# State-space scan on Trainium2: the skip and state terms enter the output sum as two identity products of 512 columns per chunk instead of eight of 128

## The chip, the core and the metric

The kernel runs on one core of one Trainium2 chip. The metric is the device time of one execution in microseconds (us). The core's engines work side by side and meet only at semaphores: PE (TensorE, matrix products), DVE (VectorE), ACT (ScalarE), POOL (GpSimd) and SP (SyncE, which here issues transfers). Each of them takes its own instructions in the order in which they are written.

## The reference, cut to what matters

The program is four blocks in a row, each of them followed by a layer norm and a residual: attention, a mixture of experts, a state-space layer (Mamba2) and a four-bit feed-forward layer. The change lies in the third. Of that, this is what matters:

```python
Y_diag = jnp.einsum('bcshn,bczhn,bhcsz,bczhp->bcshp', Cm, Bm, Lm, X)    # within a chunk of 128 tokens
...                                                                     # states: a recurrence over the chunks
Y_off = jnp.einsum('bcshn,bchpn,bhcs->bcshp', Cm, states, state_decay_out)
...
y_ssm = ssd_chunk_scan(x_in * dt[..., None], -dt, Bm, Cm, CHUNK)        # Y_diag + Y_off
Du = D[None, None, :, None] * x_in
yf = (y_ssm + Du).reshape(b, L, D_INNER)
out = jnp.einsum('bld,ed->ble', yf * jax.nn.silu(z + z_bias), out_proj_w)
```

There are 2048 tokens in 16 chunks of 128, 64 heads of 8 channels (512 channels), and 8 groups of 8 heads. The output of a chunk, 512 channels by 128 tokens, is the sum of three terms: the one within the chunk (`Y_diag`), the one from the state that the chunks before left (`Y_off`, "state term"), and the skip term `Du`.

## The kernel before

**Layout.** In `scan`, channels lie on the 128 partitions and tokens along the columns. A chunk's output is four blocks of 128 channels (`XT` is 4), and all four fit one bank of PE's accumulator: `Yd`, 128 partitions by 4 x 128 columns of f32. `xc` holds the inputs of the scan, each row of blocks 2048 tokens long; after its use as input, `xc[:, 0:4, chunk]` is overwritten by the skip term (DVE, L2169) and `xc[:, 4:8, chunk]` by the state term, a gain times `Yo` (DVE, L2186). Both are added to `Yd` by PE as products with the identity `g.ident`.

**Loops.** A chunk has 8 groups of heads, one per step s = 0 to 7, and four pairs of groups; pair m of a chunk fills block m of `Yd`. For each group, PE makes a difference matrix into one of two banks `D0` (`difference`, L2279, bf16), ACT takes its exponential into one of 6 buffers `EX` (L2244), and DVE multiplies it by the masked products `CBm` (L2180). When both groups of a pair are there, PE makes `within(pair, 0)` and, one step later, `within(pair, 1)`: 16 small products (L2330), in four column strips of the array. The first half of `within` starts with the identity products of this pair (L2324). When all four pairs of a chunk are done, DVE multiplies `Yd` into `z` (`combine`, L2162).

**Order on PE.** It is written out by hand (L2345 to L2367). In step s of chunk c, with n = 8c + s, PE issues `difference(n + 2)`, then a half of `within`, then one piece of the work for the next chunk: in step 0 the state sums `gathered` (L2302), in steps 1 and 2 the transposes (L2261, L2268), in steps 3 and 4 `from_state` (L2310, gives `Yo`), in steps 5 and 6 `products` (L2291, give `CBm` of the next chunk), in step 7 nothing. Pair 0 of chunk c falls to steps 3 and 4, pair 1 to 5 and 6, pair 2 to 7 and 0, pair 3 to 1 and 2 of the following chunk.

**Waits that matter.** `difference(n)` waits for the exponential of n - 2 (two banks). At pair 0, PE also waits for `comb` (DVE has read the former chunk's `Yd`), `dx_ready` (skip term) and `yo_used` (state term). ACT's exponential of n waits for `yd_done` of the pair that used its buffer, 6 groups before. After step 7, ACT copies the next chunk's `CBm` out (`products_out`, L2223) ahead of the next exponential, once PE's `products` of step 6 are done. In step 1, DVE makes the next state (`Ss` and `Sc`, L2147 and L2155), which ACT copies in step 2 (L2232) ahead of the exponential of step 3.

Of the kernel before, what the change touches and what calls it, by code (L numbers as in the profile page):

```python
# [1552 lines left out]
XT = DI // P  # L1553
# [486 lines left out]
def scan(nc, g, xc, z, decT, diff):  # L2040
# [3 lines left out]
    with ExitStack() as ctx:  # L2044
# [23 lines left out]
        Yo, Yd = pb("Yo", [P, XT, P]), pb("Yd", [P, XT, P])  # L2068
# [9 lines left out]
        def cols(c):  # L2078
            return slice(c * P, (c + 1) * P)

        with nc.Block() as block:
# [174 lines left out]
            def _(pe):  # L2256
# [57 lines left out]
                def within(pair, half):  # L2314
                    c, m = divmod(pair, 4)
                    if half == 0:
                        pe.wait_ge(m_ready, 2 * pair + 2)
                        if m == 0:
                            if c:
                                pe.wait_ge(comb, c)  # L2320
                            pe.wait_ge(dx_ready, c + 1)
                            pe.wait_ge(yo_used, c + 1)
                        for part in (m, XT + m):
                            pe.matmul(Yd[:, m, :], g.ident[:, :], xc[:, part, cols(c)], start=(part == m), stop=False,  # L2324
                                      skip_group_check=True)
                    for j in range(2 * half, 2 * half + 2):
                        for q in range(4):
                            n = 2 * pair + q // 2
                            w0 = (4 * m + q) * QW + WINDOW[j]
                            mm = pe.matmul(Yd[32 * q:32 * q + 32, m, :], Xm[:, c % 2, w0:w0 + 32],  # L2330
                                           EX[n % ER][:, 4 * (q % 2) + j, :], start=False, stop=(j == 3),
                                           skip_group_check=True)
                    if half:
                        mm.then_inc(yd_done, 1)
# [10 lines left out]
                for c in range(NC):  # L2345
                    more = c + 1 < NC
                    for s in range(SG):
                        n = c * SG + s
                        if n + 2 < NG8:
                            difference(n + 2)  # L2350
                        if s % 2 == 1 and n >= 3:
                            within((n - 3) // 2, 0)
                        if s % 2 == 0 and n >= 4:
                            within((n - 4) // 2, 1)
                        if s == 0 and more:
                            gathered(c)
                        if s == 1 and more:
                            turn_b(c + 1)
                        if s == 2 and more:
                            turn_x(c + 1)  # L2360
                        if s in (3, 4) and more:
                            from_state(c + 1, s - 3)
                        if s in (5, 6) and more:
                            products(c + 1, s - 5)
                within(NG8 // 2 - 2, 1)
                for half in range(2):
                    within(NG8 // 2 - 1, half)  # L2367
# [537 lines left out]
```

## Time and profile before

| what | value |
|---|---|
| median of 3 runs | 1413.68 us (1413.45 to 1414.91) |
| the profiled execution | 1413.97 us, of which its span is 1412.2 us |
| PE busy in the span | 1215.2 us (86%) |
| DVE, ACT busy in the span | 751.0 us (53%), 598.8 us (42%) |
| the scan | from about 777 to 1037 us of the span |
| one chunk of the scan | 15.73 us |

Between the profiled execution's time and its span lie 1.8 us in which no instruction is recorded. Busy time of PE is no measure of its peak, since matmuls overlap in the records: the time between the starts of two of them is what one costs. An f32 product is two passes, so one product is two matmul records. "Idle before" tells how long an engine stood and what released it; the waits on the chip can also be queued behind earlier instructions, so one reads them together with the order in which the engine's instructions are written.

### The profile page before, as it was taken

What the parts mean: (1) busy time and instruction counts of PE and PEld (TensorE: products, weight loads), DVE (VectorE), ACT (ScalarE), POOL (GpSimd) and SP (SyncE); (2) the same over time, 40 slices, a digit from 0 to 9 for tenths busy, and PEclk for the clock granted to TensorE, in tenths of its full rate; (3) what the DMA queues carried; (4) which work ended last, traced back from release to release, by engine and by line L of the source; (5) the groups of instructions that cost most, each with busy time, mean ns of one, the idle gap of its engine ahead of it and who ended that gap; (6) DMA issues with size and microseconds to landing.
All of it is one profiled execution on the core that took longest, in us unless ns stands there. A gap on an engine that the chain in (4) does not pass through costs nothing. (4 is left out here: it accounts for less than half of the span.)

```text
span 1412.2 us, 23565 instructions
## 1 busy us (share of the span) xinstructions
PE 1215.2 (86%) x8855; PEld 760.7 (54%) x8904; DVE 751.0 (53%) x1455; ACT 598.8 (42%) x984; POOL 209.9 (15%) x355
## 2 busy tenths in 40 slices
PE   6957799754999999468896799999989999999998
PEld 5834466442555666223342566666666455665557
DVE  5757867427321111268699687888766921111114
ACT  2436588423211222164687666677633311111112
POOL 5621273240260000223000101000100000000000
PEclk9979899775999999768998899999999999999999
DMA  4759445409510111320300211111152100000001
GB/s 149 229 180 216 107 107 117 97 4 342 205 60 19 45 45 45 111 89 10 56 1 1 51 45 38 38 44 46 36 139 63 53 0 0 0 1 1 0 0 60
DMA packets 100342, 100.71 MB, mean 71 GB/s; under 512 B 27998, under 2 KB 81790, under 8 KB 100238
## 3 DMA queue, kind: packets, MB, share of 16 engines
q1 hardware_dynamic: 97166, 94.93, 23.8%
q0 software_dynamic: 3072, 4.36, 1.2%
q8 instruction: 70, 1.15, 0.4%
q14 instruction: 34, 0.28, 0.1%
HBM read 69.58 MB, written 29.28 MB: 70 GB/s over the span
## 5 line engine op out<-in xcount | busy, mean ns | idle before, releaser
L2709 ACT ACTIVATE tl_gelu<-tl_G 128x512 f32<-128x512 f32 x64 | 38.2, 597 | 248.1 <-PE tl_U L2760 248.1
L2180 DVE SCALAR_TENSOR_TENSOR y<-y,sc_CBm 128x1024 f32<-128x1024 f32 x86 | 104.0, 1220 | 32.1 <-ACT y L2244 32.1
L2760 PE MATMUL tl_G<-tl_xT,tl_w1T 128*128 128x512 f32 x256 | 120.3, 592 | 0.0
L2760 PE MATMUL tl_U<-tl_xT,tl_w1T 128*128 128x512 f32 x256 | 120.3, 592 | 0.0
L2007 PE MATMUL si_B<-si_xnT,si_wT 128*128 128x512 f32 x256 | 115.4, 611 | 5.0 <-ACT ss_z L1938 4.4
L2279 PE MATMUL sc_D<-x 128*128 128x512 bf16 x208 | 66.4, 383 | 36.5 <-PEq L1651 14.3
L2562 DVE SCALAR_TENSOR_TENSOR ss_z<-tl_gelu,tl_U 128x512 f32<-128x512 f32 x32 | 22.0, 687 | 136.9 <-ACT tl_gelu L2709 136.9
L2244 ACT ACTIVATE y<-sc_D 128x1024 f32<-128x1024 f32 x86 | 86.4, 1029 | 7.4 <-PE sc_Yd L2330 6.6
L2007 PEld LDWEIGHTS si_B<-si_xnT,si_wT 128*128 128x128 f32 x256 | 49.4, 196 | 71.8 <-issue 60.4
L644 DVE TENSOR_REDUCE loc_nmax<-loc_psS 128x2 f32<-128x512 f32 (+1 forms) x128 | 79.6, 664 | 13.2 <-PE loc_psS L763 13.1
L1522 PE MATMUL ex_bank<-ex_wgu,ex_xnT 128*128 x184 | 82.9, 593 | 0.6 <-ACT ex_xnT L1407 0.6
L2760 PEld LDWEIGHTS tl_U<-tl_xT,tl_w1T 128*128 128x128 f32 x256 | 48.6, 190 | 61.2 <-issue 61.2
L1345 DVE TENSOR_TENSOR ex_xnT<-ex_silus,ex_bank 128x512 f32<-128x512 f32 x23 | 15.8, 687 | 109.4 <-ACT ex_silus L1422 109.4
L2760 PEld LDWEIGHTS tl_G<-tl_xT,tl_w1T 128*128 128x128 f32 x256 | 48.3, 190 | 39.4 <-issue 36.7
L736 ACT ACTIVATE loc_probs<-loc_psX 128x1024 f32<-128x1024 f32 x64 | 65.5, 1024 | 3.1 <-PE loc_psX L782 1.7
L728 ACT ACTIVATE qst<-loc_psM 32x512 bf16<-32x512 f32 x64 | 37.7, 589 | 57.2 <-PE loc_psM L772 56.7
L2777 PE MATMUL tl_O<-tl_w2T,tl_hid 128*128 128x256 f32 x256 | 60.6, 379 | 0.1
L2562 DVE SCALAR_TENSOR_TENSOR tl_hid<-tl_gelu,tl_U 128x512 f32<-128x512 f32 x32 | 21.9, 683 | 72.6 <-ACT tl_gelu L2709 72.6
L2180 DVE SCALAR_TENSOR_TENSOR sc_exm<-sc_exm,sc_CBm 128x1024 f32<-128x1024 f32 x42 | 50.8, 1220 | 14.4 <-ACT sc_exm L2244 14.4
L2777 PEld LDWEIGHTS tl_O<-tl_w2T,tl_hid 128*128 128x128 f32 x256 | 48.3, 190 | 18.8 <-issue 12.9
L2777 PE MATMUL tl_O<-tl_w2T,ss_z 128*128 128x256 f32 x256 | 58.0, 379 | 0.0
L2330 PE MATMUL sc_Yd<-y,sc_Xm 128*32 128x128 f32 x1376 | 55.0, 279 | 0.0
(368 smaller groups left out, 2358.4 us busy)
## 6 DMA issues: line engine op xcount, KB each, us to landing
ex_wgu<-in_L_ffn_gate_up_proj SPq DMA_DIRECT2D x8, 1024.0 KB, 13.8
qst<-rest_qk SPq DMA_DIRECT2D x30, 256.0 KB, 4.7
kst<-rest_qk SPq DMA_DIRECT2D x30, 256.0 KB, 4.7
rest_qk<-proj_parts SPq DMA_DIRECT2D x24, 256.0 KB, 3.2
vall<-rest_v SPq DMA_DIRECT2D x4, 1088.0 KB, 8.4
rest_v<-proj_vrow SPq DMA_DIRECT2D x16, 256.0 KB, 2.5
ex_wd<-in_L_ffn_down_proj SPq DMA_DIRECT2D x8, 512.0 KB, 12.3
sc_gain<-rest_rep SPq DMA_DIRECT2D x16, 256.0 KB, 3.3
```

What stands on the lines that cost most here:

```text
L644: dve.tensor_reduce(out=nmax[:, s, 2 * p:2 * p + 2], in_=psS[(2 * n + p) % 3][:, :, lo:hi], axis=AX.X, op=ALU.max, negate=True).then_inc(m ...
L736: act.activation(probs[:, n % 2, :, :, :], psX[:, :, :, :], ACT.Exp, scale=HD ** -0.5).then_inc(exp_done, 1)
L1522: mm = pe.matmul(banks[2 * v + half][:, :], xsT[:, v, c, :], wgu[:, bass.ds(e, 1), c, half * FI:(half + 1) * FI] .rearrange("p e n -> p (e ...
L2007: mm = pe.matmul(B[k % 4][:, :], wT[:, c, w0:w0 + P], xnT[:, c, q * 512:(q + 1) * 512], start=(c == 0), stop=(c == CT - 1))
L2180: dve.scalar_tensor_tensor(out=EX[n % ER], in0=EX[n % ER], scalar=1.0, in1=CBm[:, u, s % 2, s // 2, :].unsqueeze(1).to_broadcast([P, GV, P ...
L2244: act.activation(EX[n % ER].rearrange("p h n -> p (h n)"), D0[n % 2][:, :, :].rearrange("p a n -> p (a n)"), ACT.Exp).then_inc(exp_done, 1)
L2279: mm = pe.matmul(D0[n % 2][:, k, :], dl[:, c % 2, s, :], dm[:, n % DR, 4 * k:4 * k + 4, :], start=True, stop=True)
L2330: mm = pe.matmul(Yd[32 * q:32 * q + 32, m, :], Xm[:, c % 2, w0:w0 + 32], EX[n % ER][:, 4 * (q % 2) + j, :], start=False, stop=(j == 3), sk ...
L2562: dve.scalar_tensor_tensor(out=hid[q % 2][:, j, :], in0=gelu[:, n % 2, :], scalar=FP4_SCALE, in1=U[n % 2][:, :], op0=ALU.mult, op1=ALU.mul ...
L2709: act.activation(gelu[:, n % 2, :], G[n % 2][:, :], ACT.Gelu_apprx_tanh).then_inc(gelu_ready, 1)
L2760: mm = pe.matmul(bank[:, :], w1T[:, i, c, j * P:(j + 1) * P], xT[:, q % 2, c, :], start=(c == 0), stop=(c == CT - 1))
L2777: mm = pe.matmul(O[t % 2][:, 0:H], hid[q % 2][:, k, (j // 4) * P:(j // 4 + 1) * P], w2T[:, k, :], start=(k == 0), stop=(k == MT - 1))
```

## The change

At pair 0 of each chunk PE now issues two identity products of 512 columns: one adds the four blocks of the skip term, the other the four blocks of the state term. They write the whole bank `Yd`. At pairs 1, 2 and 3 no identity product is left. The waits stay where they were, and the first product of a chunk clears what was in the bank, as the first of each pair did before. Nothing on the other engines is changed.

```diff
                             pe.wait_ge(dx_ready, c + 1)
                             pe.wait_ge(yo_used, c + 1)
-                        for part in (m, XT + m):
-                            pe.matmul(Yd[:, m, :], g.ident[:, :], xc[:, part, cols(c)], start=(part == m), stop=False,
-                                      skip_group_check=True)
+                            for part in (0, XT):
+                                pe.matmul(Yd[:, :, :], g.ident[:, :], xc[:, part:part + XT, cols(c)],
+                                          start=(part == 0), stop=False, skip_group_check=True)
                     for j in range(2 * half, 2 * half + 2):
```

On PE, from pair 0 of a chunk to the last `products` of the next chunk (steps 3 to 6; `sc_Yd` is the sum, `sc_D` the differences, `sc_W` the products), there stood before:

```order
L2324 MATMUL sc_Yd<-ss_xc,ident 128x128 x2
L2330 MATMUL sc_Yd<-y,sc_Xm 32x128 x8
L2310 MATMUL sc_Yo<-ss_xc,sc_Sn 128x128 x2
L2279 MATMUL sc_D<-x 128x512 x2
L2330 MATMUL sc_Yd<-y,sc_Xm 32x128 x8
L2310 MATMUL sc_Yo<-ss_xc,sc_Sn 128x128 x2
L2279 MATMUL sc_D<-x 128x512 x2
L2324 MATMUL sc_Yd<-ss_xc,ident 128x128 x2
L2330 MATMUL sc_Yd<-y,sc_Xm 32x128 x8
L2291 MATMUL sc_W<-ss_xc 128x128 x4
```

The same place on PE, with the change:

```order
L2324 MATMUL sc_Yd<-ss_xc,ident 128x512 x2
L2330 MATMUL sc_Yd<-y,sc_Xm 32x128 x8
L2310 MATMUL sc_Yo<-ss_xc,sc_Sn 128x128 x2
L2279 MATMUL sc_D<-x 128x512 x2
L2330 MATMUL sc_Yd<-y,sc_Xm 32x128 x8
L2310 MATMUL sc_Yo<-ss_xc,sc_Sn 128x128 x2
L2279 MATMUL sc_D<-x 128x512 x2
L2330 MATMUL sc_Yd<-y,sc_Xm 32x128 x8
L2291 MATMUL sc_W<-ss_xc 128x128 x4
```

The two products at pair 0 are four times as wide, and the two at pair 1, ahead of `products`, are gone.

The end of the last chunk on PE, from its pair 0 to the end of the scan, before:

```order
L2324 MATMUL sc_Yd<-ss_xc,ident 128x128 x2
L2330 MATMUL sc_Yd<-y,sc_Xm 32x128 x8
L2279 MATMUL sc_D<-x 128x512 x2
L2330 MATMUL sc_Yd<-y,sc_Xm 32x128 x8
L2279 MATMUL sc_D<-x 128x512 x2
L2324 MATMUL sc_Yd<-ss_xc,ident 128x128 x2
L2330 MATMUL sc_Yd<-y,sc_Xm 32x128 x16
L2324 MATMUL sc_Yd<-ss_xc,ident 128x128 x2
L2330 MATMUL sc_Yd<-sc_exm,sc_Xm 32x128 x16
L2324 MATMUL sc_Yd<-ss_xc,ident 128x128 x2
L2330 MATMUL sc_Yd<-y,sc_Xm 32x128 x16
```

And with the change:

```order
L2324 MATMUL sc_Yd<-ss_xc,ident 128x512 x2
L2330 MATMUL sc_Yd<-y,sc_Xm 32x128 x8
L2279 MATMUL sc_D<-x 128x512 x2
L2330 MATMUL sc_Yd<-y,sc_Xm 32x128 x8
L2279 MATMUL sc_D<-x 128x512 x2
L2330 MATMUL sc_Yd<-y,sc_Xm 32x128 x16
L2330 MATMUL sc_Yd<-sc_exm,sc_Xm 32x128 x16
L2330 MATMUL sc_Yd<-y,sc_Xm 32x128 x16
```

Pair 3, the last of the program's scan, now begins with its own small products; no other engine's order differs.

## Rows read from the trace of the kernel before

**Rows 1.** The page, 40 equal slices of the span: PE's busy tenths.

```profile
PE   6957799754999999468896799999989999999998
```

**Rows 2.** Windows in chunk 10: us, each engine's busy us (instructions), PE clock.

```profile
942.98:945.21 2.23, 1.62 (x24) 1.09 (x23) 0.01 (x1) 2.12 (x4) 1.22 (x2) 1.00 0.02 6
...
945.21:951.00 5.79, 5.36 (x81) 3.52 (x83) 5.53 (x8) 3.80 (x6) 0.00 (x0) 1.00 0.17 50
951.00:958.71 7.71, 7.47 (x102) 5.27 (x105) 7.03 (x7) 4.87 (x7) 0.00 (x0) 1.00 0.19 46
```

**Rows 3.** Timeline, steps 0 to 3: start us, us, engine, line, [idle before <-releaser].

```profile
943.09 1.08 ACT L2223 ACTIVATE sc_CBm<-sc_W 128x512 f32<-128x512 f32 x2 [2.41 <-PE sc_W L2291]
...
944.06 1.95 ACT L2244 ACTIVATE y<-sc_D 128x1024 f32<-128x1024 f32 x2
945.20 1.23 DVE L2180 SCALAR_TENSOR_TENSOR y<-y,sc_CBm 128x1024 f32<-128x1024 f32 x1 [2.40 <-ACT y L2244]
...
945.24 0.59 PE L2279 MATMUL sc_D<-x 128*128 128x512 bf16 x2 [0.64 <-ACT y L2244]
...
946.94 1.22 DVE L2180 SCALAR_TENSOR_TENSOR y<-y,sc_CBm 128x1024 f32<-128x1024 f32 x1
...
948.98 0.85 ACT L2232 ACTIVATE sc_Sn<-sc_Sc 64x256 f32<-64x256 f32 x2 [1.42 <-DVE sc_Sc L2155]
...
949.86 1.02 ACT L2244 ACTIVATE sc_exm<-sc_D 128x1024 f32<-128x1024 f32 x1
...
951.03 0.59 PE L2279 MATMUL sc_D<-x 128*128 128x512 bf16 x2 [0.27 <-ACT sc_exm L2244]
```

**Rows 4.** Timeline, steps 3 to 7, and line L2223's waits (us, times).

```profile
951.46 0.61 PE L2324 MATMUL sc_Yd<-ss_xc,ident 128*128 128x128 f32 x4
...
951.99 0.64 PE L2330 MATMUL sc_Yd<-y,sc_Xm 128*32 128x128 f32 x16
...
954.76 0.59 PE L2279 MATMUL sc_D<-x 128*128 128x512 bf16 x2
...
955.20 0.61 PE L2324 MATMUL sc_Yd<-ss_xc,ident 128*128 128x128 f32 x4
...
955.73 0.64 PE L2330 MATMUL sc_Yd<-sc_exm,sc_Xm 128*32 128x128 f32 x16
...
958.83 1.08 ACT L2223 ACTIVATE sc_CBm<-sc_W 128x512 f32<-128x512 f32 x2 [2.41 <-PE sc_W L2291]
...
  PE sc_W L2291: 38.3, 16
```

**Rows 5.** Timeline of PE: step 2, without identity products; the feed-forward's 512-column f32 passes.

```profile
949.00 0.59 PE L2279 MATMUL sc_D<-x 128*128 128x512 bf16 x2
...
949.52 0.64 PE L2330 MATMUL sc_Yd<-y,sc_Xm 128*32 128x128 f32 x16
...
1301.23 1.88 PE L2760 MATMUL tl_G<-tl_xT,tl_w1T 128*128 128x512 f32 x4
1302.95 1.88 PE L2760 MATMUL tl_U<-tl_xT,tl_w1T 128*128 128x512 f32 x4
```

**Rows 6.** Timeline, the end of the last chunk.

```profile
1031.16 1.94 ACT L2244 ACTIVATE y<-sc_D 128x1024 f32<-128x1024 f32 x2 [1.36 <-PE sc_Yd L2330]
...
1032.22 2.36 DVE L2180 SCALAR_TENSOR_TENSOR y<-y,sc_CBm 128x1024 f32<-128x1024 f32 x2 [0.25 <-ACT y L2244]
...
1034.63 0.52 PEld L2324 LDWEIGHTS sc_Yd<-ss_xc,ident 128*128 128x128 f32 x4 [0.22 <-DVE y L2180]
...
1035.27 1.08 PE L2330 MATMUL sc_Yd<-y,sc_Xm 128*32 128x128 f32 x32
1036.49 0.69 DVE L2162 TENSOR_TENSOR ss_z<-ss_z,sc_Yd 128x512 f32<-128x512 f32 x1 [1.92 <-PE sc_Yd L2330]
```

**Rows 7.** The chain that ended last, its first piece; a window behind the scan.

```profile
1037.45 3.81 DMA tl_wT<-in_L_attn_out_proj_w
...
1040.00:1060.00 20.00, 18.69 (x77) 16.10 (x78) 13.77 (x44) 5.71 (x15) 0.00 (x0) 0.86 0.94 239
```

## The prediction

> **What bounds the kernel now.** I began with the page's 40 slices: the scan, about 777 to 1037 us, is slices 23 to 30, and PE is at 9 tenths or more in six of these eight [rows 1]. That share doesn't say whether PE sets the pace there, so I cut one chunk into stretches at the places where PE stands waiting. PE stands twice in a chunk, each time at `difference`, each time for an exponential of ACT: 0.64 us in step 0 and 0.27 us in step 3 [rows 3]. Between those places it issues without a wait that the rows show. So the chunk has two parts with different limits, and the reader should see them as a ring of 15.74 us, the time between two copies of `CBm` on ACT (943.09 and 958.83) [rows 3, 4].
>
> The first part runs from the end of PE's `products` in step 6 to the `difference` of step 3 in the next chunk. PE doesn't set it. ACT copies `CBm` at 943.09, having stood 2.41 us for PE's `products`; then come the exponentials at 944.06, and DVE's masked product at 945.20, for which DVE had stood 2.40 us; then the next masked product at 946.94 and, after the state update on DVE, ACT's copy of the state at 948.98, for which ACT stood 1.42 us; then the exponential at 949.86, and PE's `difference` at 951.03, released by it [rows 3]. Each link starts when the one before ends. PE's steps 0 to 2 lie beside that chain and reach its end 0.27 us early.
>
> The second part runs from that `difference` at 951.03 to the last of `products`, which releases ACT at 958.83: 7.80 us. Here PE is the chain: the stretch 951.00 to 958.71 is 7.71 us long, PE is busy for 7.47 of it with a few records missing, at a granted clock of 1.00, and ACT waits at the end of it [rows 2, 4]. That wait comes 16 times, 38.3 us in all or 2.4 us each, so every chunk ends like this one [rows 4]; the first of the 16 belongs to the start of the scan, and the other 15 close the 15 rounds in which there is a next chunk to prepare.
>
> What stands behind the scan starts when it ends: the first piece of the chain that ended last is a load that is issued at 1037.45, 0.3 us after the last product on DVE ends at 1037.18 [rows 6, 7]. A shift of the scan's end moves all of it.
>
> **The change, part by part.** First the cost of one narrow group, the four passes of 128 columns at one pair. In step 3, `difference` starts at 951.03 and the small products at 951.99, 0.96 us apart; at pair 1 it is 954.76 to 955.73, 0.97 us [rows 3, 4]. In step 2, where no identity products stand between the two, it is 949.00 to 949.52, 0.52 us [rows 5]. A narrow group costs PE 0.44 us. The turn from full to 32-column products is in both figures, so it stays and cancels.
>
> Then one wide group, four passes of 512 columns, f32, at full clock. The scan has none. The nearest rows are the feed-forward's products of the same width, type and pass count, which also load weights for each pass: four of them take 1302.95 - 1301.23 = 1.72 us from start to start [rows 5]. They differ in that the new operand is four runs of 128 columns, where the rows read one run. I take 1.72. The bounds of the unknown: below, the price of four instructions whatever their width, 0.44 us; above, twice the row, 3.44 us, if the broken-up read halves the rate. I take the middle row because it is four times the narrow group's 0.44 (1.76) to within 3%, so f32 passes here cost by columns.
>
> Now where each lies. **Pair 0** (step 3) goes from 0.44 to 1.72 us: +1.28, at the head of the part in which PE is the chain. **Pair 1** (step 5) loses 0.44 in the same part. **Pair 2** (step 7) loses 0.44 just behind that part and ahead of the 0.64 us wait in step 0: it costs and gains nothing, and that wait becomes 1.08. **Pair 3** (step 1) loses 0.44 ahead of the 0.27 us wait in step 3: that wait becomes 0.71. So PE's work per chunk is almost unchanged, 4 x 0.44 = 1.76 before and 1.72 now, but 0.84 us of it has moved from where PE waits to where others wait for PE. One round costs 1.28 - 0.44 = **+0.84 us**, and 15 rounds 12.6 us.
>
> Who is delayed behind pair 0: PE's own steps 3 and 4 by 1.28 us, so `yd_done` of pair 0, on which the exponential of group 6 waits, and after that DVE's masked products of groups 6 and 7. ACT has 2.41 us of waiting before the `CBm` copy and DVE 2.40 us before step 0, and both grow by 0.84 [rows 3]; a delay of 1.28 is covered. Without that cover it would add up to 1.28 per round. SP's loads of the next differences hang on `diff_done`, which comes at most 1.28 us later in a round that is 0.84 longer; none of PE's waits in these rows is for a load.
>
> **Last chunk.** There is nothing to prepare, and its end hangs on pair 0. ACT's last two exponentials start at 1031.16, released by PE's pair 0; they release DVE at 1032.22, and DVE's second masked product releases PE's pair 3 at 1034.63 [rows 6]. All three move by 1.28 us. Pair 3 then begins with its small products, which had to wait for the identity group until 1035.27: 0.64 us are saved there. Net +0.64 us.
>
> **The sum**: 12.6 + 0.64 = 13.2 us. The profiled execution took 1413.97 us (1412.2 of span and 1.8 around it), so it becomes 1427.2; the median of the runs shown is 0.3 lower, and I predict 1413.68 + 13.2 = **1426.9 us**. Some uncertainty stays behind the scan: between 1040 and 1060 us the granted clock is 0.86 on average, so part of that stretch ran at 1.2 GHz after PE stood still at the scan's end [rows 7]. It cost some 0.14 x 20 = 2.8 us of PE's time, and a shifted start can land better or worse by a part of that.
>
> **The rivals.** (1) *Wide passes are priced by instruction*. If four wide passes cost as little as four narrow ones, 0.44 us, pair 0 costs nothing more, pair 1's 0.44 is gained in 15 rounds, and the last chunk gains its 0.64: 1413.7 - 6.6 - 0.6 = 1406.5 us. It decides for faster once four wide passes take less than two narrow groups, 0.88 us or 0.22 each; the rows have 0.43 each, and no sign of a fixed part that large [rows 5]. The Trainium skill has a rule that leans this way: "TensorE: Matmul & The Clock Gate", section "Back-to-back issue gap", states for a stream of weight loads and products about 81 ns per product at 128 columns and 131 ns at 512. By that ratio, 1.62, a wide group would be an estimated 0.71 us and the time about 1411; the trace disagrees, with 1.72 us against 0.44, a ratio of 3.9.
>
> (2) *PE is the bound all the way round*. If the waits of 0.64 and 0.27 us were not a limit of the other engines but slack that PE's order recovers, only PE's total would count: 1.72 - 1.76 = -0.04 us in 16 chunks, 1413.0 us, no change. Against it: DVE and ACT stand 2.40 and 2.41 us in the same chunk, and the chain through them has no gap [rows 3].
>
> (3) *More than I forecast*: the four-run operand is read more slowly, or the clock falls in the longer waits. With twice the pass, 3.44 us, each chunk costs 1.72 more, 16 x 1.72 = 27.5 on top: 1454 us. A partial effect lies between. Against it: nothing in the rows shows such a read, for or against; the clock is 1.00 in all three stretches, waits included [rows 2], and PE's busy share falls little (a round of 16.57 instead of 15.73).
>
> **How the numbers follow.** The forecast has 0.84, rival (1) 0.04, (2) 0.06, (3) 0.06. Within the forecast, a reading error of 0.1 us per round is 1.5 us, and the clock behind the scan up to another 1.4: 1424 to 1430 us. That holds about 8 in 10 by itself, so the range needn't reach to the rivals. A measurement of this kernel can tell about 0.2%, 2.8 us, from no change. Faster is (1): 0.04; same is (2): 0.06; slower is the forecast and (3): 0.90.
>
> **What would show it.** Right: in the changed kernel's timeline, `difference` of step 3 to the small products is 2.24 us (0.52 + 1.72) and at step 5 0.52; step 3 to step 7 takes 8.55 us instead of 7.71, step 0 to step 3 stays at 5.79; PE's waits grow to about 1.08 and 0.71; `CBm` copies come every 16.57 us. Wrong: four wide passes that take other than 1.72 us; a stretch from step 0 to step 3 that shortens, which would mean PE had its part in that chain; a wait on PE inside steps 3 to 6, for `comb`, an exponential or a load, which would mean that the delay of pair 0 went round through another engine.

## The result, and the profile after

The change made the kernel slower. Its first four runs had a median of 1428.95 us (1427.43 to 1434.33) against 1413.57 for the kernel before, a ratio of 1.011 (95% interval 1.0091 to 1.0129); five more, taken later, had 1427.88 us (1427.09 to 1429.32) against 1413.71, a ratio of 1.0101 (1.0086 to 1.0116). The forecast was 1426.9, in a range of 1424 to 1430.

The windows of the changed kernel, cut at the same places of chunk 10 as [rows 2] (us, then busy us of PE, its weight loads, DVE, ACT and POOL, with instructions, then PE's clock, the DMA engines' share and GB/s):

```profile
950.67:952.90 2.23, 1.02 (x19) 0.49 (x18) 0.01 (x1) 2.11 (x4) 1.22 (x2) 1.00 0.02 6
952.90:958.69 5.79, 4.92 (x77) 2.92 (x78) 5.52 (x8) 3.80 (x6) 0.00 (x0) 1.00 0.16 50
958.69:967.23 8.54, 8.46 (x99) 4.83 (x101) 7.14 (x7) 4.88 (x7) 0.00 (x0) 1.00 0.17 41
```

The part from step 0 to step 3 is 5.79 us as before, though PE is busy for less of it (4.92 us, 5.36 before). The part from step 3 to step 7 has grown from 7.71 to 8.54. The clock is 1.00 in all three, as before.

The timeline of the same chunk, with the rows that answer [rows 3] and [rows 4] (start us, us, engine, line, and in brackets the idle time and what ended it):

```profile
950.79 1.09 ACT L2223 ACTIVATE sc_CBm<-sc_W 128x512 f32<-128x512 f32 x2 [1.96 <-PE sc_W L2291]
...
952.89 1.22 DVE L2180 SCALAR_TENSOR_TENSOR y<-y,sc_CBm 128x1024 f32<-128x1024 f32 x1 [2.65 <-ACT y L2244]
...
952.93 0.59 PE L2279 MATMUL sc_D<-x 128*128 128x512 bf16 x2 [1.08 <-ACT y L2244]
...
956.67 0.86 ACT L2232 ACTIVATE sc_Sn<-sc_Sc 64x256 f32<-64x256 f32 x2 [1.42 <-DVE sc_Sc L2155]
...
957.55 1.02 ACT L2244 ACTIVATE sc_exm<-sc_D 128x1024 f32<-128x1024 f32 x1
...
958.72 0.59 PE L2279 MATMUL sc_D<-x 128*128 128x512 bf16 x2 [0.72 <-ACT sc_exm L2244]
...
959.15 1.88 PE L2324 MATMUL sc_Yd<-ss_xc,ident 128*128 128x512 f32 x4
...
960.96 0.65 PE L2330 MATMUL sc_Yd<-y,sc_Xm 128*32 128x128 f32 x16
...
963.38 2.01 ACT L2244 ACTIVATE y<-sc_D 128x1024 f32<-128x1024 f32 x2 [1.33 <-PE sc_Yd L2330]
...
963.73 0.59 PE L2279 MATMUL sc_D<-x 128*128 128x512 bf16 x2
...
964.25 0.64 PE L2330 MATMUL sc_Yd<-sc_exm,sc_Xm 128*32 128x128 f32 x16
...
967.35 1.09 ACT L2223 ACTIVATE sc_CBm<-sc_W 128x512 f32<-128x512 f32 x2 [1.96 <-PE sc_W L2291]
```

Read it as a ring again. From `CBm` copy to `CBm` copy it is 16.56 us, 15.74 before. PE's two waits are 1.08 and 0.72 where they were 0.64 and 0.27: the identity work that stood ahead of them is gone, and PE waits for as long as it used to work there. From the `difference` of step 3 to the small products it is 960.96 - 958.72 = 2.24 us, 0.96 before, and at step 5 it is 964.25 - 963.73 = 0.52, 0.97 before.

The end of the last chunk, to be held against [rows 6]:

```profile
1044.25 1.94 ACT L2244 ACTIVATE y<-sc_D 128x1024 f32<-128x1024 f32 x2 [2.83 <-PE sc_Yd L2330]
...
1045.31 2.36 DVE L2180 SCALAR_TENSOR_TENSOR y<-y,sc_CBm 128x1024 f32<-128x1024 f32 x2 [1.52 <-ACT y L2244]
...
1047.72 1.08 PE L2330 MATMUL sc_Yd<-y,sc_Xm 128*32 128x128 f32 x32 [1.18 <-DVE y L2180]
1048.94 0.69 DVE L2162 TENSOR_TENSOR ss_z<-ss_z,sc_Yd 128x512 f32<-128x512 f32 x1 [1.27 <-PE sc_Yd L2330]
```

ACT now stands 2.83 us for pair 0 (1.36 before), DVE 1.52 for ACT (0.25), and pair 3's small products follow DVE at once. From the start of the last two exponentials to the start of the last product on DVE it is 4.69 us, and it was 5.33: the 0.64 us that pair 3 gives back.

The scan is counted here from the first weight load of PE's first `difference` (the record of the first product itself is missing in some of the traces) to the end of this last row. The start before, and after:

```profile
777.33 0.14 PEld L2279 LDWEIGHTS sc_D<-x 128*128 128x128 bf16 x2 [14.70 <-issue]
...
776.75 0.14 PEld L2279 LDWEIGHTS sc_D<-x 128*128 128x128 bf16 x2 [14.70 <-issue]
```

It ends at 1037.18 and 1049.63: 259.85 us before, 272.88 after, **13.03 us more**. In the second profile of the changed kernel (the first experiment below) it is 272.89. The two profiled executions differ by 13.5 us in all, so the rest lies outside the scan. PE's first product behind it stood 4.96 us for its load before, 6.64 after, and 5.01 in the second profile of the changed kernel:

```profile
1041.31 23.02 PE L2735 MATMUL tl_O<-tl_wT,ss_z 128*128 128x256 f32 x96 [4.96 <-DMA tl_wT<-in_L_attn_out_proj_w]
...
1055.44 6.92 PE L2735 MATMUL tl_O<-tl_wT,ss_z 128*128 128x256 f32 x24 [6.64 <-DMA tl_wT<-in_L_attn_out_proj_w]
...
1054.25 7.96 PE L2735 MATMUL tl_O<-tl_wT,ss_z 128*128 128x256 f32 x25 [5.01 <-DMA tl_wT<-in_L_attn_out_proj_w]
```

So the later load is no fixed part of what the change does. Over all eleven profiles of this document, with the same code outside the scan, the stretch ahead of it was 774.7 to 781.1 us long and the one behind it 374.4 to 377.0. A median of whole runs therefore tells less about the scan than one profile of it does, and below each run's round (one chunk of the scan) stands beside its time.

### The profile page after: what moved, and what is told of

Its sections match the earlier page's. It is cut to its first block and busy times, and to the rows that moved or that the text cites. A ratio compares the mean times of both kernels' runs of the same rounds, so it can differ in the third digit from the quotient of the medians.

```text
span 1425.7 us, 23181 instructions
## 1 busy us (share of the span) xinstructions
PE 1212.9 (85%) x8663; PEld 734.2 (51%) x8712; DVE 752.1 (53%) x1455; ACT 598.9 (42%) x984; POOL 210.2 (15%) x355
## 5 line engine op out<-in xcount | busy, mean ns | idle before, releaser
L644 DVE TENSOR_REDUCE loc_nmax<-loc_psS 128x2 f32<-128x512 f32 (+1 forms) x128 | 79.6, 663 | 13.7 <-PE loc_psS L763 13.5
## 6 DMA issues: line engine op xcount, KB each, us to landing
ex_wgu<-in_L_ffn_gate_up_proj SPq DMA_DIRECT2D x8, 1024.0 KB, 13.8
```

The costliest lines, as they stand in the source:

```text
L644: dve.tensor_reduce(out=nmax[:, s, 2 * p:2 * p + 2], in_=psS[(2 * n + p) % 3][:, :, lo:hi], axis=AX.X, op=ALU.max, negate=True).then_inc(m ...
```

## The experiments

Two theories are named in most of them. By **P** (place), PE's work between the `difference` of step 3 and the last of `products` in step 6 counts in full, and elsewhere it fills PE's waits. By **W** (width), it is the wide products that cost, by their width, their broken-up read or their write to the whole bank.

**The changed kernel again.** No edit.

> The changed kernel once more. Theory P (place: PE's work between the difference of step 3 and the last of the products in step 6 counts in full, other PE work of a chunk fills PE's waits): a round of the scan 16.56 us, of which step 3 to step 7 takes 8.54 and step 0 to step 3 stays at 5.79; 13 to 14 us over before, about 1427 us. What is open besides: its four runs so far lay 7 us apart, those of before 2.6. If that spread belongs to the scan, the scan of this profile will be another length than the last one's; if it belongs to the load and the clock behind the scan, the scan is the same to 0.6 us and the first output product behind it starts at another distance from the scan's end.

Measured: 1427.88 us; the scan is the same to 0.01 us, a round is 16.56 us. What differs between the two profiles is the load behind the scan, 6.64 and 5.01 us of waiting, and the stretch ahead of it. But both profiles are of short executions, 1427.43 and 1427.09 us. The one of 1434.33 left none, so it stays open where its 7 us lie.

**All eight narrow products at pair 0.**

```diff
-                            for part in (0, XT):
-                                pe.matmul(Yd[:, :, :], g.ident[:, :], xc[:, part:part + XT, cols(c)],
-                                          start=(part == 0), stop=False, skip_group_check=True)
+                            for i in range(XT):
+                                for part in (i, XT + i):
+                                    pe.matmul(Yd[:, i, :], g.ident[:, :], xc[:, part, cols(c)],
+                                              start=(part == 0), stop=False, skip_group_check=True)
```

> All eight products of 128 columns, unchanged, but all at pair 0. Theory P: pair 0 has 16 narrow passes, 1.76 us, in place of 4, so +1.32, pair 1 loses 0.44: +0.88 a round, +0.9 in the last chunk, 14.1 us over before: 1427.7 us, like the change. Rival W: as before, 1413.6 us, since no wide product is there.

Measured: 1428.31 us, ratio 1.0103 (1.0084 to 1.0122); a round is 16.63 us. The group on PE's timeline, behind the `difference` of step 3:

```profile
909.72 0.59 PE L2279 MATMUL sc_D<-x 128*128 128x512 bf16 x2 [0.72 <-ACT sc_exm L2244]
910.15 1.95 PE L2325 MATMUL sc_Yd<-ss_xc,ident 128*128 128x128 f32 x16
```

Sixteen narrow passes take 1.95 us to the end of the last, four wide ones 1.88. The loss is there with no wide product in the kernel: W falls as the cause.

**Two products of 256 columns at pair 0, two at pair 2.**

```diff
-                            for part in (0, XT):
-                                pe.matmul(Yd[:, :, :], g.ident[:, :], xc[:, part:part + XT, cols(c)],
-                                          start=(part == 0), stop=False, skip_group_check=True)
+                        if m % 2 == 0:
+                            for part in (m, XT + m):
+                                pe.matmul(Yd[:, m:m + 2, :], g.ident[:, :], xc[:, part:part + 2, cols(c)],
+                                          start=(part == m), stop=False, skip_group_check=True)
```

> Four products of 256 columns, two at pair 0 and two at pair 2: half of the widening, at places that leave steps 3 to 6 with as much identity work as before. Theory P: pair 0 goes from 0.44 to 0.86, pair 1 loses 0.44: -0.02 us a round, step 0's wait falls from 0.64 to about 0.2, 1413.2 us, no difference from before. Rival W (width costs): about half of the change's loss, 1420 us.

Measured: 1414.23 us over 12 runs, ratio 0.9997 (0.9986 to 1.0007); a round is 15.71 us. PE's timeline at pair 0, and the `difference` of step 0:

```profile
920.20 1.02 PE L2325 MATMUL sc_Yd<-ss_xc,ident 128*128 128x256 f32 x4
...
929.69 0.59 PE L2279 MATMUL sc_D<-x 128*128 128x512 bf16 x2 [0.22 <-ACT y L2244]
```

Half the number of products, twice the width, the same work in steps 3 to 6, and no difference. The wait in step 0 has fallen from 0.64 to 0.22: the work of pair 2 that was added there came out of it.

**A third wide product at pair 0.**

```diff
-                            for part in (0, XT):
+                            for part in (0, 0, XT):
```

> The changed kernel with the first wide product issued twice (the second overwrites the first): 6 wide passes at pair 0 instead of 4. Theory P: 0.86 us more in each chunk, all of it on the path: a round of 17.42 us, 15 x 0.86 + 0.86 = 13.8 us over the change: about 1442 us. If the delay of pair 0 began to be absorbed by waits of ACT and DVE, less; if it went round through another engine as well, more.

Measured: 1440.86 us, ratio 1.0186 (1.0165 to 1.0206), 13.0 over the 1427.88 of the changed kernel; a round is 17.42 us, as expected, and the scan is 286.66 us, 13.78 more than the changed kernel's, where 13.8 was expected.

```profile
914.60 2.74 PE L2324 MATMUL sc_Yd<-ss_xc,ident 128*128 128x512 f32 x6
```

The group grew from 1.88 to 2.74 us and the round from 16.56 to 17.42, both by 0.86. None of the added work at pair 0 is absorbed by a wait, and none of it is paid a second time by way of another engine.

**Both wide products at pair 2.** The bank is then cleared by the first small product of each column strip at pair 0.

```diff
                             if c:
                                 pe.wait_ge(comb, c)
+                        if m == 2:
                             pe.wait_ge(dx_ready, c + 1)
                             pe.wait_ge(yo_used, c + 1)
                             for part in (0, XT):
                                 pe.matmul(Yd[:, :, :], g.ident[:, :], xc[:, part:part + XT, cols(c)],
-                                          start=(part == 0), stop=False, skip_group_check=True)
+                                          start=False, stop=False, skip_group_check=True)
...
-                                           EX[n % ER][:, 4 * (q % 2) + j, :], start=False, stop=(j == 3),
+                                           EX[n % ER][:, 4 * (q % 2) + j, :], start=(m == 0 and j == 0), stop=(j == 3),
```

> The same two products of 512 columns, but at pair 2 (step 7), where PE stood waiting; the bank is cleared by the first small products of pair 0. Theory P: steps 3 to 6 lose both narrow groups of before, 7.71 - 0.88 = 6.83 us from step 3 to step 7; step 7 to step 0 grows from 2.23 to about 2.87, step 0 to step 3 shrinks to about 5.15 with a wait of 0.07 left on PE, a round is 14.85 us, and the time 15 x 0.88 + 0.5 = 13.7 under before: 1400 us. Rival W (the wide products are what costs, by their width, their broken-up read or their whole-bank write): as slow as the change, about 1427 us, wherever they stand. Rival Q (PE bound all the way round): no change against before, 1413 us.

Measured: 1406.14 us, ratio 0.9942 (0.9928 to 0.9957); a round is 15.14 us. The same two instructions that cost 13 us at pair 0 are part of a gain of 8 here. But theory P had said 14.85, and 1400 us. The windows of chunk 9 from step 3, step 7 and step 0 on:

```profile
933.57:940.68 7.11, 6.89 (x95) 4.08 (x96) 6.60 (x8) 4.70 (x7) 0.00 (x0) 1.00 0.21 49
940.68:943.51 2.83, 2.67 (x23) 1.25 (x22) 1.10 (x2) 2.71 (x4) 1.22 (x2) 1.00 0.04 10
943.51:948.70 5.19, 4.93 (x81) 2.90 (x78) 4.79 (x7) 3.20 (x6) 0.00 (x0) 1.00 0.16 53
```

Step 3 to step 7 is 7.11 us, not 6.83, and the other two parts, 2.83 and 5.19, are about as expected (2.87 and 5.15). The timeline of its steps 4 and 5:

```profile
935.47 0.66 ACT L2213 ACTIVATE sc_Xm<-sc_W 128x256 f32<-128x256 f32 x2 [0.61 <-DVE sc_Xd L2137]
...
936.01 1.03 ACT L2244 ACTIVATE sc_exm<-sc_D 128x1024 f32<-128x1024 f32 x1
...
937.16 0.13 PEld L2279 LDWEIGHTS sc_D<-x 128*128 128x128 bf16 x2 [0.29 <-issue]
```

PE's `difference` of step 5 waits for the exponential that starts at 936.01. That one is queued on ACT behind the copies of `Xm`, which had waited 0.61 us for DVE. The profile books the 0.29 us on PE's weight load, and as "issue"; what it is, one sees from the semaphore in the code (`exp_done`) and the end of the exponential at 937.04.

**The same, with ACT's copies of Xm one exponential later.**

```diff
-                        if s == 4 and c + 1 < NC:
+                        if s == 5 and c + 1 < NC:
                             turned_x(c + 1)
```

> wide_pair2 (both wide products at pair 2, step 7), and ACT makes its copies of Xm after the exponential of step 5 instead of after that of step 4. Its round with the old order was 15.14 us, not 14.85: PE stood 0.29 at the difference of step 5, since the exponential that releases it came behind ACT's copy of Xm, which had waited 0.61 for DVE. Theory P with that wait: it goes, step 3 to step 7 takes 6.83 instead of 7.12, a round 14.85 us, 15 x 0.29 = 4.4 us under wide_pair2 and about 12 under before: 1402 us. Rival: DVE's own chain in steps 2 to 5 is what is late, and not the order on ACT; then the wait only moves to another place, a round stays at 15.1 us, 1406 us.

Measured: 1399.94 us, ratio 0.9898 (0.9882 to 0.9915); a round is 14.85 us. On ACT the two exponentials now go first, and PE's `difference` of step 5 has no wait:

```profile
941.80 1.95 ACT L2244 ACTIVATE y<-sc_D 128x1024 f32<-128x1024 f32 x2
...
943.61 0.70 ACT L2213 ACTIVATE sc_Xm<-sc_W 128x256 f32<-128x256 f32 x2
...
944.87 0.59 PE L2279 MATMUL sc_D<-x 128*128 128x512 bf16 x2
```

Its scan starts and ends at these rows:

```profile
776.76 0.13 PEld L2279 LDWEIGHTS sc_D<-x 128*128 128x128 bf16 x2 [14.70 <-issue]
...
1022.51 0.69 DVE L2162 TENSOR_TENSOR ss_z<-ss_z,sc_Yd 128x512 f32<-128x512 f32 x1 [1.79 <-PE sc_Yd L2331]
```

It takes 246.44 us, 13.41 less than that of the kernel before, and 4.34 less than with the old order on ACT (250.78), where 4.4 was expected. It is the fastest version here, 14.2 us under the kernel before by the medians of the same chip.

**The kernel before, with that order on ACT alone.** The edit is the last one, made in the kernel before.

> The kernel before, with ACT's copies of Xm after the exponential of step 5 instead of after that of step 4, and nothing else. Theory P: in the kernel before PE reaches the difference of step 5 after that exponential is done, so the order on ACT costs nothing there: a round stays at 15.73 us, 1413.7 us. Rival (the order on ACT is a gain of its own, whatever PE does): 4 us under before, 1410 us.

Measured: 1414.12 us over 10 runs, ratio 1.0004 (0.9993 to 1.0014); a round is 15.73 us. The scan is 259.85 us in both. The order on ACT is worth 0.29 us a round only once PE reaches the `difference` of step 5 before that exponential is done, that is, once the identity work ahead of it is gone.

**Both wide products at pair 3.** As at pair 2, with `if m == 3`.

> Both wide products at pair 3 (step 1), where before PE had 0.27 us of waiting ahead of it and now has 0.71 with the narrow group gone. Theory P: step 0 to step 3 grows from 5.79 to 5.79 - 0.27 - 0.44 + 1.72 = 6.80 us, step 3 to step 7 falls to 7.12 as in wide_pair2, step 7 to step 0 stays at 2.23: a round of 16.15 us, +0.42 against before, 6 to 8 us over it: 1420 us. Place decides between +0.83, -0.59 and this. Rival W (the wide products cost wherever they stand): like one of the two others.

Measured: 1424.08 us, ratio 1.0066 (1.0049 to 1.0083); a round is 16.28 us, and the scan is 268.98 us, 9.13 more than before. The windows from step 0 and step 3 on, cut like those above:

```profile
934.07:940.69 6.62, 6.59 (x82) 3.73 (x83) 5.09 (x7) 4.43 (x7) 0.00 (x0) 1.00 0.13 41
940.69:948.12 7.43, 7.02 (x99) 4.11 (x97) 6.92 (x8) 4.17 (x6) 0.00 (x0) 1.00 0.19 47
```

The time lies where expected between the other places, though 4 us later than worked out. Step 0 to step 3 is 6.62 us, where 6.80 was expected, and PE is now busy nearly all through it. Step 3 to step 7 is 7.43 us, where 7.12 was expected. The rows for that:

```profile
940.44 0.69 DVE L2162 TENSOR_TENSOR ss_z<-ss_z,sc_Yd 128x512 f32<-128x512 f32 x1 [1.50 <-PE sc_Yd L2331]
...
942.18 0.68 DVE L2137 TENSOR_TENSOR sc_Xd<-sc_W,ss_decT 128x512 f32<-128x512 f32 x1
...
942.90 0.66 ACT L2213 ACTIVATE sc_Xm<-sc_W 128x256 f32<-128x256 f32 x2 [1.45 <-DVE sc_Xd L2137]
...
943.44 1.03 ACT L2244 ACTIVATE sc_exm<-sc_D 128x1024 f32<-128x1024 f32 x1
...
944.62 0.59 PE L2279 MATMUL sc_D<-x 128*128 128x512 bf16 x2 [0.41 <-ACT sc_exm L2244]
```

In step 2, DVE waits 1.50 us for pair 3 before it can combine the chunk (0.23 in the kernel before); after one masked product it makes `Xd`, for which ACT's copies of `Xm` wait 1.45 us, and behind these copies comes the exponential on which PE's `difference` of step 5 waits. This link was read from the trace and not tried by itself.

**No identity products.**

```diff
-                            for part in (0, XT):
-                                pe.matmul(Yd[:, :, :], g.ident[:, :], xc[:, part:part + XT, cols(c)],
-                                          start=(part == 0), stop=False, skip_group_check=True)
...
-                                           EX[n % ER][:, 4 * (q % 2) + j, :], start=False, stop=(j == 3),
+                                           EX[n % ER][:, 4 * (q % 2) + j, :], start=(m == 0 and j == 0), stop=(j == 3),
```

> All identity products are left out: the skip and state terms are computed but not added to the output. Theory P: PE saves 1.76 us of work in a round, but the round is set by the ring, in which steps 3 to 6 fall to 7.12 us (ACT's copy of Xm is then in the way, as in wide_pair2) and the other two parts stay at 5.79 and 2.23: 15.14 us, the same as wide_pair2, about 1405 us. So the wide products at pair 2 would be shown to cost nothing there. Rival Q (PE's work counts everywhere): 16 x 1.76 = 28 us under before, 1385 us.

Measured: 1402.22 us, ratio 0.9922 (0.9902 to 0.9941); a round is 15.02 us, 0.12 less than expected and than with both products at pair 2. In PE's timeline the waits of steps 0 and 3 stand where the products were:

```profile
890.43 0.59 PE L2279 MATMUL sc_D<-x 128*128 128x512 bf16 x2 [1.08 <-ACT y L2244]
...
896.22 0.59 PE L2279 MATMUL sc_D<-x 128*128 128x512 bf16 x2 [0.71 <-ACT sc_exm L2244]
```

1.08 + 0.71 = 1.79 us of waiting in each round, and the wide group needs 1.72. The products' whole work at pair 2 costs 0.12 us a round, not 1.72; where the 0.12 arise was not tried.

## Why the prediction was right, point by point

**What bounds the scan.** Right. The ring of two parts holds. Step 0 to step 3, the part of ACT and DVE, stayed at 5.79 us with less work on PE beside it; it grew (6.62) only where both wide products were put into it. Step 3 to step 7, the part of PE, took up every change of PE's work. To the 7.71 and 8.54 us of the kernels before and after come two more windows, with both wide products at pair 2 and the new order on ACT, and with three wide products at pair 0:

```profile
941.55:948.38 6.83, 6.80 (x97) 4.08 (x97) 6.49 (x8) 4.76 (x7) 0.00 (x0) 1.00 0.20 54
...
966.40:975.80 9.40, 9.37 (x102) 5.20 (x102) 7.16 (x7) 4.88 (x7) 0.00 (x0) 1.00 0.16 37
```

The four hold 0, 0.88, 1.72 and 2.58 us of identity work, and each is 6.83 and that work to 0.01 us. The forecast for the 8.54 was 8.55.

**The price of the groups.** Right. The narrow group's 0.44 us was taken from the space between two rows, and step 5 shrank by 0.45. For the wide group no row of the scan stood, and of the bounds 0.44 and 3.44 the feed-forward's 1.72 was taken: it measured 2.24 - 0.52 = 1.72 us, with an operand in four runs of 128 columns. So rival (1), and with it the ratio of 1.62 that the Trainium skill's "TensorE: Matmul & The Clock Gate" gives in "Back-to-back issue gap", didn't hold for these f32 products: the ratio is 1.72 to 0.44, 3.9.

**The sum.** 0.84 us a round was forecast, 0.83 measured (16.56 - 15.73); 13.2 us in all were forecast, and the scan grew by 13.03. The medians are 14.2 and 15.4 us apart, and one of the first four runs, 1434.33, lies outside the range: the scan is the better test of the sum. The forecast had allowed for 1.4 us of clock behind the scan. There the granted clock is 0.84 over the first 22 us both before and after, and the load that landed later in the first profile didn't do so in the second.

**What was wrong in it.** The step on who is delayed behind pair 0 said that the waits of ACT and DVE "both grow by 0.84", from 2.41 and 2.40 us. They went to 1.96 and 2.65. What it left out is that the delay of pair 0 comes off them. The rows of the kernel before:

```profile
953.32 3.10 ACT L2244 ACTIVATE y<-sc_D 128x1024 f32<-128x1024 f32 x3
...
955.58 0.69 DVE L2169 TENSOR_TENSOR ss_xc<-ss_xc,sc_skip 128x512 f32<-128x512 f32 x1
...
956.19 2.35 DVE L2180 SCALAR_TENSOR_TENSOR y<-y,sc_CBm 128x1024 f32<-128x1024 f32 x2
```

And of the changed kernel:

```profile
963.29 0.69 DVE L2169 TENSOR_TENSOR ss_xc<-ss_xc,sc_skip 128x512 f32<-128x512 f32 x1
...
964.44 2.36 DVE L2180 SCALAR_TENSOR_TENSOR y<-y,sc_CBm 128x1024 f32<-128x1024 f32 x2 [0.46 <-ACT y L2244]
```

Counted from the `difference` of step 3, ACT's last exponentials (groups 6 and 7) end at 5.39 us in the kernel before and at 6.67 in the changed one, 1.28 later in a round that is 0.83 longer: 2.41 + 0.83 - 1.28 = 1.96. DVE's masked products of these groups start only 0.56 later (at 5.16 and 5.72), since in the kernel before they stood behind the skip term's product on DVE and not behind an exponential: 2.40 + 0.83 - 0.56 = 2.67, against 2.65 measured. The conclusion stands, that the delay is covered: both engines still wait at the end of the round. With the third wide product ACT's wait is 1.96 again, so its 0.86 us are covered too.

**The rivals.** Rival (2), PE as the bound all the way round, falls with the change itself, for which it had said no difference, and with the kernel without identity products: by it that kernel would have been 28 us faster, and it is 12. Rival (3), a slower read or a lower clock, falls with the 1.72 us and the clock of 1.00.

**What wasn't foreseen, in the experiments.** The first use of theory P for a gain was wrong by 0.29 us a round: it took PE's part as free of waits at any length, and with both narrow groups gone from it PE came to wait for the exponential of step 5.

## What to carry to other kernels

Before moving work on an engine, cut one round of the loop at the places where that engine waits, and ask in which piece the work lies now and in which it would land: here the same 1.72 us of products in place of the narrow ones made the scan 13.0 us longer, 9.1 longer or 9.1 shorter, at three places of one instruction stream. Fewer and wider instructions gain nothing where the engine is paid by columns, as here (0.44 us for four f32 passes of 128 columns, 1.72 for four of 512), so look first at whether there is an overhead to save. And when work is taken out of a piece that sets the pace, look for the wait just behind it, which no row shows before.

## What the runs showed of the hardware

An f32 product's moving operand in four runs of 128 columns streamed as fast as one in a single run: four passes took 1.88 us to the end of the last in both. The scan repeated to 0.01 us between the two profiles of the changed kernel, while whole runs of the same kernel differed by up to 7 us; where that spread comes from was not tried.
